# Linear attention with queries on the feature partitions, four row groups for the scores, four column groups for the mix

### What is the reference?

```python
def _L1_attn_ref(X, Wq, Wv, q_norm_w, v_norm_w):
    def rms_norm_multihead(x, weight):
        return x * rsqrt(mean(x * x, axis=-1) + 1e-8) * weight
    H, d = q_norm_w.shape                                    # 16 heads of 16 features
    K = X.reshape(B, L, H, d)
    Q = rms_norm_multihead((X @ Wq.T).reshape(B, L, H, d), q_norm_w)
    V = rms_norm_multihead((X @ Wv.T).reshape(B, L, H, d), v_norm_w)
    W = cumsum(einsum('blhd,blhe->blhde', K, V), axis=1)
    return einsum('blhd,blhde->blhe', Q, W).reshape(B, L, D)
...
x = x + _L1_attn_ref(_layernorm(x), ...)
x = x + _L1_xattn_ref(_layernorm(x), ctx_1024, mask, ...)
x = x + _L1_ffn_ref(_layernorm(x), ...)
```

### Which lines change?

The queries are projected straight onto the feature partitions. VectorE multiplies them by the norm weight and by a mask that keeps the even or the odd head of each block of 32 partitions. Their lengths are not divided out then: squares are summed per head by a product with `own`, and the reciprocals are spread over the features and multiplied in at the output, together with the norm weight of the values. The scores are eight products, each of which contracts over 32 partitions (a row group) and has two heads side by side in its 224 columns. VectorE masks three of the four banks; the fourth is copied by ScalarE and masked by GpSimd. The mix is 16 products of 32 output partitions (a column group), with the values padded with zeros to 32 columns a head. Two products with the identity turn the result and add it in bank 3. GpSimd no longer zeroes the keys. The key projection of the cross attention moves ahead of the transposition, in the place of seven filler products, and its remainder `k1l` behind the next normalisation.

```diff
-CB = {"wkv": 0, "gate0": 384, "gate1": 416, "eb1": 432, "own": 496, "normq": 504, "end": 506}
-ROWS = {"bo_a": 0, "bo_x": 256, "b2_x": 512, "gbias0": 768, "gbias1": 784, "temp": 792, "lower": 793, "normv": 1049, "end": 1305}
+CB = {"wkv": 0, "gate0": 384, "gate1": 416, "eb1": 432, "own": 496, "normq": 504, "normv": 508, "end": 510}
+ROWS = {"bo_a": 0, "bo_x": 256, "b2_x": 512, "gbias0": 768, "gbias1": 784, "temp": 792, "lower": 793, "end": 1049}
...
-        qz = kz[:, :, :, :].rearrange("p a b i -> p (a b) i").rearrange("p (k h) i -> p k h i", k=KT)
+        qm, vpad = kz[:, 0:KT, :, :], qsq[:, 0:2 * D].rearrange("p (h d) -> p h d", d=32)
+        qm2, qrT, oTn = qT[:, 0:KT, :], qT[:, KT:2 * KT, :], qT[:, 2 * KT:3 * KT, :]
...
-        WHILE_NORMED = {LN_A: 7, LN_M: 9, LN_C: 7, LN_D: 7, LN_E: 7, LN_F: 7}
-        D_BANKS = (6, 7, 4, 5)
-        LN_BANKS = {LN_A: (7, 6), LN_B: (0, 3), LN_M: (0, 3), LN_C: (0, 3), LN_D: (0, 2), LN_E: (0, 7), LN_F: (0, 7)}
+        WHILE_NORMED = {LN_A: 7, LN_M: 9, LN_C: 7, LN_E: 7, LN_F: 7}
+        D_BANKS = (6, 7, 5, 1)
+        LN_BANKS = {LN_A: (7, 6), LN_B: (0, 3), LN_M: (0, 3), LN_C: (0, 3), LN_D: (0, 6), LN_E: (0, 7), LN_F: (0, 7)}
...
-                pool.wait_ge(s("cb_loaded"), 16)
-                for k in range(KT):
-                    pool.wait_ge(s(f"ln_half{k}"), LN_D + 1)
-                    nc.gpsimd.tensor_tensor(qz[:, k], xT[:, k, :].unsqueeze(1).to_broadcast([P, 8, T]),
-                                            cb[:, CB["own"]:CB["own"] + 8].unsqueeze(2).to_broadcast([P, 8, T]), ALU.mult).then_inc(s("d_kz"), 1)
+                pool.wait_ge(s("x_turned"), 2)
+                nc.gpsimd.memset(qsq[:, 0:2 * D], 0.0).then_inc(s("d_cleared"), 1)
+                pool.wait_ge(s("d_q_recip"), 1)
+                nc.gpsimd.tensor_copy(qsq[:, 768:1024].rearrange("p (h d) -> p h d", d=16), qss[:, 0:H].unsqueeze(2).to_broadcast([T, H, 16])).then_inc(s("d_q_wide"), 1)
+                pool.wait_ge(s("late_loaded"), 48)
+                pool.wait_ge(s("d_kept"), 1)
+                nc.gpsimd.tensor_tensor(prob[:, 3], prob[:, 3], causal[:, :].unsqueeze(1).to_broadcast([T, 4, T]), ALU.mult).then_inc(s("d_masked_p"), 1)
...
-                for n in range(2):
-                    act.wait_ge(s("d_qv"), n + 1)
-                    A(qsq[:, 256 * n:256 * n + 256], ps[1 - n][0:T, 0:D], ACT.Square).then_inc(s("d_squared"), 1)
-                    act.wait_ge(s("d_mean"), n + 1)
-                    A(qss[:, H * n:H * n + H], qss[:, H * n:H * n + H], ACT.Sqrt, scale=1.0 / 16, bias=eps8[:, :]).then_inc(s("d_rooted"), 1)
-                act.wait_ge(s("cb_loaded"), 16)
-                act.wait_ge(s("d_turned"), 1)
-                for k in range(KT):
-                    A(qT[:, k, :], ps[2][:, k * T:(k + 1) * T], ACT.Copy, scale=cb[:, CB["normq"] + k:CB["normq"] + k + 1]).then_inc(s("d_qT"), 1)
                 act.wait_ge(s("l1_k"), 1)
                 A(k1h[:, :], ps[4][:, 0:S2E], ACT.Copy).then_inc(s("k1_hi"), 1)
+                act.wait_ge(s("cb_loaded"), 16)
+                act.wait_ge(s("d_q"), 2)
+                A(qm2[:, 1, :], ps[1][:, 0:T], ACT.Square).then_inc(s("d_q_squared"), 1)
+                act.wait_ge(s("d_qm"), 1)
+                A(qm2[:, 0, :], ps[2][:, 0:T], ACT.Square).then_inc(s("d_q_squared"), 1)
+                act.wait_ge(s("d_v"), 1)
+                A(qsq[:, 512:768], ps[0][0:T, 0:D], ACT.Square).then_inc(s("d_v_squared"), 1)
+                act.wait_ge(s("d_q_sums"), 1)
+                A(qss[:, 0:H], ps[2][0:T, T:T + H], ACT.Sqrt, scale=1.0 / 16, bias=eps8[:, :]).then_inc(s("d_q_rooted"), 1)
+                act.wait_ge(s("d_v_sums"), 1)
+                A(qss[:, H:2 * H], qss[:, H:2 * H], ACT.Sqrt, scale=1.0 / 16, bias=eps8[:, :]).then_inc(s("d_v_rooted"), 1)
+                act.wait_ge(s("d_scores"), 4)
+                A(prob[:, 3], ps[D_BANKS[3]][0:T, 0:4 * T].rearrange("p (h i) -> p h i", i=T), ACT.Copy).then_inc(s("d_kept"), 1)
+                act.wait_ge(s("d_spread"), 1)
+                for k in range(KT):
+                    at = CB["normv"] + k
+                    A(qrT[:, k, :], ps[0][:, k * T:(k + 1) * T], ACT.Copy, scale=cb[:, at:at + 1]).then_inc(s("d_qrT"), 1)
...
-                qv = qsq[:, 512:1024]
                 by_head = lambda ap: ap.rearrange("p (h d) -> p h d", d=16)
-                for n in range(2):
-                    dve.wait_ge(s("d_squared"), n + 1)
-                    V.tensor_reduce(qss[:, H * n:H * n + H], by_head(qsq[:, 256 * n:256 * n + 256]), AX, ALU.add).then_inc(s("d_mean"), 1)
-                    half = slice(256 * n, 256 * n + 256)
-                    dve.wait_ge(s("d_rooted"), n + 1)
-                    c.link(V.reciprocal(qss[:, H * n:H * n + H], qss[:, H * n:H * n + H]))
-                    ins = V.tensor_tensor(by_head(qv[:, half]), by_head(ps[1 - n][0:T, 0:D]), qss[:, H * n:H * n + H].unsqueeze(2).to_broadcast([T, H, 16]), ALU.mult)
-                    if n == 0:
-                        ins.then_inc(s("d_norm"), 1)
-                    else:
-                        c.link(ins)
-                V.tensor_tensor(qv[:, 256:512], qv[:, 256:512], row("normv", 256), ALU.mult).then_inc(s("d_vn"), 1)
-                dve.wait_ge(s("k1_hi"), 1)
-                V.tensor_tensor(k1l[:, :], ps[4][:, 0:S2E], k1h[:, :].bitcast(F32), ALU.subtract).then_inc(s("k1_lo"), 1)
+
+                def d_mask(r):
+                    dve.wait_ge(s("d_scores"), r + 1)
+                    V.tensor_tensor(prob[:, r], ps[D_BANKS[r]][0:T, 0:4 * T].rearrange("p (h i) -> p h i", i=T),
+                                    causal[:, :].unsqueeze(1).to_broadcast([T, 4, T]), ALU.mult).then_inc(s("d_masked"), 1)
+
+                dve.wait_ge(s("cb_loaded"), 16)
+                for k in range(KT):
+                    dve.wait_ge(s("d_q"), k + 1)
+                    if k == 1:
+                        dve.wait_ge(s("d_q_squared"), 1)
+                    at = CB["normq"] + 2 * k
+                    V.tensor_tensor(qm[:, k], ps[2 - k][:, 0:T].unsqueeze(1).to_broadcast([P, 2, T]),
+                                    cb[:, at:at + 2].unsqueeze(2).to_broadcast([P, 2, T]), ALU.mult).then_inc(s("d_qm"), 1)
+                dve.wait_ge(s("d_v_squared"), 1)
+                V.tensor_reduce(qss[:, H:2 * H], by_head(qsq[:, 512:768]), AX, ALU.add).then_inc(s("d_v_sums"), 1)
+                dve.wait_ge(s("d_q_rooted"), 1)
+                V.reciprocal(qss[:, 0:H], qss[:, 0:H]).then_inc(s("d_q_recip"), 1)
                 dve.wait_ge(s("late_loaded"), 48)
-                for g in range(4):
-                    dve.wait_ge(s("d_scores"), g + 1)
-                    V.tensor_tensor(prob[:, g], ps[D_BANKS[g]][0:T, 0:4 * T].rearrange("p (h i) -> p h i", i=T),
-                                    causal[:, :].unsqueeze(1).to_broadcast([T, 4, T]), ALU.mult).then_inc(s("d_masked"), 1)
+                d_mask(0)
+                dve.wait_ge(s("d_v_rooted"), 1)
+                c.link(V.reciprocal(qss[:, H:2 * H], qss[:, H:2 * H]))
+                dve.wait_ge(s("d_cleared"), 1)
+                V.tensor_tensor(vpad.rearrange("p (j e) (q d) -> p j (e q) d", e=2, q=2)[:, :, 0:4:3, :], ps[0][0:T, 0:D].rearrange("p (j e d) -> p j e d", e=2, d=16),
+                                qss[:, H:2 * H].rearrange("p (j e) -> p j e", e=2).unsqueeze(3).to_broadcast([T, 8, 2, 16]), ALU.mult).then_inc(s("d_vn"), 1)
+                d_mask(1)
+                d_mask(2)
+                dve.wait_ge(s("d_mixed"), 1)
+                dve.wait_ge(s("d_qrT"), 2)
+                V.tensor_tensor(oTn, ps[2][:, 2 * T:4 * T].rearrange("p (k i) -> p k i", i=T), qrT, ALU.mult).then_inc(s("d_o"), 1)
...
+                dve.wait_ge(s("k1_hi"), 1)
+                V.tensor_tensor(k1l[:, :], ps[4][:, 0:S2E], k1h[:, :].bitcast(F32), ALU.subtract).then_inc(s("k1_lo"), 1)
...
-                keep_clock(WHILE_NORMED[LN_D])
+                for k in range(KT):
+                    ins = mm(ps[4][:, 0:S2E], wkv(k, 0, P), cT1[:, k, :], k == 0, k == KT - 1)
+                ins.then_inc(s("l1_k"), 1)
                 turn_x(LN_D)
                 add_x(3, X, True)
                 use("qv1")
-                for n in range(2):
-                    for k in range(KT):
-                        if n == 0:
-                            half_kept(LN_D, k)
-                        ins = mm(ps[1 - n][0:T, 0:D], xT[:, k, :], w("qv1", k * 512 + n * D, D), k == 0, k == KT - 1)
-                    ins.then_inc(s("d_qv"), 1)
-
+                for j in range(KT):
+                    by_features(2 - j, 0, "qv1", j * P, 2 * D, LN_D if j == 0 else None).then_inc(s("d_q"), 1)
                 for k in range(KT):
-                    ins = mm(ps[4][:, 0:S2E], wkv(k, 0, P), cT1[:, k, :], k == 0, k == KT - 1)
-                ins.then_inc(s("l1_k"), 1)
-                pe.wait_ge(s("d_norm"), 1)
```

(53 more changed lines are left out.)

### What did one profiled run look like?

The page is one execution under the profiler, slowest core; times in us unless marked ns, Lnnn a source line. Parts: engine busy times, 40 slices in busy tenths (PEclk is TensorE's granted clock), DMA queues, the critical chain, the costliest instruction groups (busy, mean ns, idle before and its releaser), DMA issues.

```text
span 213.4 us, 4919 instructions; the slowest of 8 cores (209.9 to 213.4 us)
## 1 busy us (share of the span) xinstructions
PE 202.9 (95%) x2033; PEld 172.2 (81%) x2033; DVE 133.7 (63%) x323; ACT 114.3 (54%) x267; POOL 10.6 (5%) x19
## 2 busy tenths in 40 slices
PE   6699799999999999999989999999899999999993
PEld 5596588776897889888869898978679779888882
DVE  2339999859614046866664354765384788887771
ACT  3025979444231734114140265885649999888860
POOL 6000024000000000000140000000000000000000
PEclk9999999999999999999999799999999999999999
DMA  6999999936301785553999859800041999910000
GB/s 102 317 318 339 317 317 345 338 104 279 103 0 57 272 279 180 175 204 131 322 302 339 352 169 329 298 5 0 3 135 66 352 296 307 391 40 0 3 0 22
DMA packets 7301, 42.19 MB, mean 198 GB/s; under 512 B 936, under 2 KB 1536, under 8 KB 2928
## 3 DMA queue, kind: packets, MB, share of 16 engines
q1 hardware_dynamic: 6992, 41.41, 57.8%
q10 hardware_dynamic: 288, 0.48, 0.9%
HBM read 41.77 MB, written 0.11 MB: 196 GB/s over the span
## 4 chain that ended last, share of the span: by engine, by line
PE 84%; DVE 9%; DMA 3%; issue 1%; ACT 1%; SPq 0%; DVEq 0%
PE bank L185 58%; PE bank L1188 8%; PE bank L1189 4%; DMA ring<-w_qk 3%; PE bank L187 3%; PE bank L189 3%; PE bank L188 3%; PE bank L1109 3%; DVE kz L544 2%; PE bank L855 2%; DVE cT L537 1%; DVE split L513 1%; PE bank L826 1%; PE bank L915 1%; DVE stats L476 1%
## 5 line engine op out<-in xcount | busy, mean ns | idle before, releaser
L185 PE MATMUL bank<-xT,ring 128*64 128x112 f32 x992 | 53.5, 269 | 2.2 <-DMA ring<-w_qk 1.8
L185 PEld LDWEIGHTS bank<-xT,ring 128*64 128x64 f32 x992 | 50.6, 143 | 6.0 <-issue 3.9
L1188 PE MATMUL bank<-split,qz 128*112 128x512 f32 x64 | 23.4, 405 | 0.0
L1189 PE MATMUL bank<-split,hl 128*112 128x256 f32 x64 | 17.9, 280 | 0.0
L458 ACT ACTIVATE hT<-bank,cb_sb 128x112 f32<-128x112 f32 x64 | 17.1, 347 | 0.0
L185 PE MATMUL bank<-ring,hT 128*112 128x256 f32 x68 | 16.4, 388 | 0.0
L855 PE MATMUL bank<-ident 128*128 128x128 f32 x92 | 14.7, 324 | 1.6 <-POOL ident L231 1.6
L775 DVE TENSOR_TENSOR hl<-hT,qz 128x448 fp32r<-128x448 f32 x16 | 10.0, 624 | 9.5 <-ACT qz L464 9.5
L855 PEld LDWEIGHTS bank<-ident 128*128 128x128 f32 x92 | 14.0, 234 | 1.8 <-POOL ident L231 1.6
L1188 PEld LDWEIGHTS bank<-split,qz 128*112 128x112 f32 x64 | 11.1, 174 | 4.4 <-DVE hl L775 0.2
L185 PEld LDWEIGHTS bank<-ring,hT 128*112 128x112 f32 x68 | 11.4, 176 | 3.1 <-DVEq L656 0.2
(11 more groups left out here) (208 smaller groups left out, 355.5 us busy)
## 6 DMA issues: line engine op xcount, KB each, us to landing
ring<-w_e SPq DMA_DIRECT2D x10, 1024.0 KB, 8.2
late<-w_e SPq DMA_DIRECT2D x6, 1024.0 KB, 12.1
ring<-w_gu SPq DMA_DIRECT2D x4, 1024.0 KB, 6.2
ring<-w_f SPq DMA_DIRECT2D x3, 1024.0 KB, 7.0
ring<-w_wq SPq DMA_DIRECT2D x2, 1024.0 KB, 11.7
ring<-w_w SPq DMA_DIRECT2D x2, 1024.0 KB, 16.8
ring<-w_dn SPq DMA_DIRECT2D x4, 512.0 KB, 4.3
ring<-w_qk SPq DMA_DIRECT2D x2, 512.0 KB, 8.1
```

The lines of the kernel that those rows point to most:

```text
L185: return nc.tensor.matmul(o, left, right, start=start, stop=stop)
L1188: nc.tensor.matmul(at[0:T, :].rearrange("p (w d) -> p w d", w=2), hh[:, e % 2, f, :], both, start=f == 0, stop=False)
L1189: ins = nc.tensor.matmul(at[0:T, D:2 * D], hl[:, e % 2, f, :], both[:, 0, :], start=False, stop=f == FT - 1)
```

### What were the times without the change?

| | before |
|---|---|
| median of the times (lowest to highest) | 219.65 us (215.13 to 226.65) |
| the profiled execution | 215.24 us |
| its span on the slowest core | 213.4 us |
| spans of its 8 cores | 209.9 to 213.4 us |
| TensorE busy, share of that span | 202.9 us, 95% |
| VectorE / ScalarE / GpSimd busy | 133.7 / 114.3 / 10.6 us |
| share of the chain that ended last: PE / DVE / DMA | 84% / 9% / 3% |

### What happened to the run time?

Faster: a run takes 0.85% less time than it did.

The changed kernel took 213.54 us (median; three of four executions within 213.37 to 213.56) against 215.13 to 215.49 us before. The ratio is 0.9915, with a 95% interval from 0.9886 to 0.9944: 0.85% faster, which is 1.8 us (1.2 to 2.5).

A forecast was written before the change was run, and what follows sets the result against it. The stretch from ready normalised input to the sum in bank 3 moves the end one for one, with VectorE the limit behind the scores. Saving about 2.7 us from 215.2 gives 212.5, plus 0.5 makes 213.0, range 210.5 to 217.5.

The forecast's parts named there:

- The packing, said to run side by side: Linear attention: eight score products take 0.9 us on four row groups side by side, the mix 0.9 on column groups.
- VectorE's masks as the limit behind the scores: Between scores and mix: VectorE masks three groups of 0.62 us, with reciprocals and value scaling, until about 111.8 us.
- The stage's saving of 2.7 us: From ready normalised input to the sum in bank 3: ends about 113.8 instead of 116.48 us, saving about 2.7.
- Half a microsecond for handovers and a falling clock: In and behind the linear attention: more handovers and a clock falling to half give back 0.5 us, 212.5 to 213.
- The total: Whole kernel: 213.0 us, range 210.5 to 217.5; chance of staying within 2% 0.82, faster by over 2% 0.12.
- The strongest other way: Row and column groups run one after another, 5.2 us more, about 219 us; no own chance, slower by over 2% 0.06.

### Why was the prediction right on the stage and wrong on the clock?

**The main cause.** Four row groups for the scores and four column groups for the mix cut TensorE's work in the linear attention: scores from 3.37 to 1.03 us, mix from 3.23 to 0.97. The stage (from the ready normalised input to the start of the next normalisation) and the normalisation behind it went from 13.0 to 10.5 us together on a core at full clock. But after the change 14 of 16 profiled cores fell to half clock in the stage or behind it, against three of eight before, and that gave back about half: averaged over the eight cores of the profiled executions the two took 13.35 us before and 12.15 after. With seven filler products in TensorE's waits all eight cores kept the full clock at 10.5 us, and the kernel took 211.65 to 212.83 us, against 214.20 of the changed kernel on the same chip (one execution) and 213.37 to 213.56 in the result. The kernel ended 0.85% faster (ratio 0.9915, 0.9886 to 0.9944), about 1.8 us.

**The packing, said to run side by side: right.** It was forecast that eight score products of 0.43 us take 0.9 us together, since four run at a time; they took 1.03. For the mix 0.9 was forecast, and it took 0.97. With all scores on one row group the eight took 3.27 us, so four row groups gave a factor of 3.2. The mix was not put on one column group alone. By the Trainium skill, "TensorE: Matmul & The Clock Gate", Why this matters for your kernels, products of 32 rows on distinct row groups run concurrently, and four tiles of 512 columns were measured at 3.07 times; this case agrees, at 224 columns of f32.

**VectorE's masks as the limit behind the scores: right.** The forecast was that VectorE, which masks three of the four banks of scores, ends the last mask at about 111.8 us and the mix waits for it. On core 2, whose stage began 0.3 us later than before, it ended at 112.1, and the mix waited 0.30 us for it. Waits of this kind are why the stage gained less than TensorE's work fell: the scores and the mix lost 4.6 us, the stage 2.5. The Trainium skill, "TensorEngine Tiling (Array Packing)", Performance Considerations, says that tiling speeds up TensorE but not the emptying of PSUM, which may become the bottleneck after a fourfold speedup. The trace agrees: VectorE's masks and its scaling of the values set the time of the mix, though the largest single wait, 1.48 us, was for the scaled values and not for a mask.

**The stage's saving of 2.7 us: nearly right.** It was 2.48 us at full clock (11.02 to 8.54). Not all of it is the packing. On core 2 the scores began 4.06 us after the first projection before (105.99 to 110.05) and 2.27 after (106.42 to 108.69), as the queries are no longer scaled and turned ahead of them and the key product of 1.43 us has moved out: 1.8 us. From the first score to the end of the mix it took 6.43 us before and 4.44 after: 2.0 us. Scaling and turning the result added 1.2 us behind the mix (1.25 us on core 6, where 0.04 stood on core 2 before). No run took the new path of the queries back alone. The side moves cost nothing that the profile of the result shows: from the next `xT` to the end all eight cores took 93.8 to 94.5 us before and after, so neither the key product that replaced seven fillers nor the key remainder, now in a later gap, is seen there.

**Half a microsecond for handovers and a falling clock: wrong, the step that failed.** The prediction saw that the clock could fall, since it already did on the slowest core before, but took it as a small extra of 0.5 us. It was 1.3 us as a mean over the cores: what they took above the full-clock time rose from 0.36 us (13.35 less 12.99) to 1.64 us (12.15 less 10.51). The handovers are no more than the 0.2 us by which the saving at full clock fell short of 2.7. A core that fell early paid 1.25 us in the stage (9.79 instead of 8.54) and 1.2 in the normalisation (3.18 instead of 1.97). The second part is made by the fillers that should hold the clock: at half clock the seven take 3.2 us, and the transposition stands behind them. With three instead of seven it was 2.11 us at half clock, but the clock then came back later, and the way from the start of the normalisation to the end of the kernel was 0.5 to 1 us longer.

**The total.** 213.0 us was forecast and 213.54 measured, inside the range; from the profiled 215.2 us the sum gave 1.0% faster, and 0.85% was measured. That this came so close is luck in part, and owed to the slowest core: it had fallen before the change as well (13.95 us for stage and normalisation), so the clock took only 0.36 us more from it (1.32 instead of 0.96), and it gained 2.1 us where the mean gained 1.2. Set against the median of 219.65 us in the table of before, 213.0 would be 3% faster, and a change of that size was not there. The prediction's sum counts from the profiled 215.2 us, but its last line names no base.

**The strongest other way: not taken.** It was that row and column groups run one after another, for 5.2 us more and a kernel slower than before. They ran side by side; with the score products alone put on one row group the kernel took 216.5 and 217.1 us, against 214.2 on the same chip.

**What stays open.** Why fillers on a quarter of the array held the clock on all eight cores, while a stage with 3.3 us of score products on a quarter of the array lost it on all eight. TensorE was busy for most of the stage in both, and the runs don't tell what decided. So that work in the waits holds the clock is shown; that idle time is what brings it down is not.

### What carries over to other kernels?

When a change makes TensorE's products in a latency-bound stage several times shorter, count the clock as a term of its own: look at the granted clock of all cores in that stretch before the change, and price the stage and the fillers behind it at half clock too. Waits that the packing opens can be filled with products into unused PSUM columns (here of the bank that holds X); seven of them, placed wholly in waits, were worth 1.4 to 2.1 us of 213.5, by few executions, not all of them taken side by side. Fillers behind such a stage cut both ways: at half clock the seven took 3.2 us instead of 1.7 and held up the transposition that stands behind them, yet with three of them the clock came back later and nothing was won on the way to the end.

### What was not expected of the hardware?

The clock fell from 2.4 to 1.2 GHz (granted clock 1.00 to 0.50) without any gap in TensorE's busy time: with the scores on one row group TensorE of core 0 was busy from 106.28 us through the last score product, which ended at 112.08, and the granted clock was at a mean of 0.72 in the stretch from 111 to 112 us. So the busy share in the trace does not say whether the clock will hold.

Fillers as narrow as 32 partitions, in the waits of the packed stage, kept eight of eight cores at full clock through it (8.58 us). With full ones no core of 16 fell to half clock.
